# A fused transformer layer on one core: the expert's row fetched by an indirect transfer, two small products made one, every engine's order rearranged

**Profile.** One profiled execution on the slowest core, in us unless ns is written; L12 is line 12 of the kernel. 1 busy time (PEld: TensorE's weight loads), 2 busy tenths in 40 slices (PEclk: granted clock), 3 DMA queues, 4 the chain that ended last, 5 costly groups with the idle time before them and its releaser, 6 DMA issues.

```text
span 1919.0 us, 63488 instructions
## 1 busy us (share of the span) xinstructions
PE 1836.4 (96%) x25286; PEld 1489.1 (78%) x25286; DVE 1629.5 (85%) x4120; ACT 1237.6 (64%) x2514; POOL 1065.0 (56%) x775
## 2 busy tenths in 40 slices
PE   4899999999999999999999999999999999999974
PEld 3688888878888887887888888788888878878762
DVE  5577888888888899888889888888988988898765
ACT  2566676666667666666766666666666676666642
POOL 0455565565565566556556655655655565565522
PEclk7899999999999999999999999999999999999985
DMA  4011122122112112112211211221121121122121
GB/s 145 9 26 37 41 46 46 40 42 44 39 44 44 37 42 44 44 38 46 42 38 44 44 44 38 41 45 40 44 44 39 40 44 44 38 47 43 44 48 28
DMA packets 337972, 83.09 MB, mean 43 GB/s; under 512 B 277007, under 2 KB 336879, under 8 KB 337903
## 3 DMA queue, kind: packets, MB, share of 16 engines
q1 hardware_dynamic: 337902, 82.12, 19.6%
HBM read 48.51 MB, written 33.55 MB: 43 GB/s over the span
## 4 chain that ended last, share of the span: by engine, by line
PE 93%; DVE 4%; POOL 1%; ACT 1%; issue 1%; SPq 0%; DMA 0%; POOLq 0%; ACTq 0%; DVEq 0%
PE pa L439 29%; PE ps L518 6%; PE pa L446 6%; PE pb L418 6%; PE ps L505 6%; PE ps L469 5%; PE ps L476 4%; PE pc L652 3%; PE pc L538 3%; PE pa L418 3%; PE ps L562 3%; PE pb L425 3%; PE pb L610 3%; PE pb L513 2%; PE ps L520 2%; PE pb L430 2%
## 5 line engine op out<-in xcount | busy, mean ns | idle before, releaser
L1106 POOL TENSOR_TENSOR yve<-ymv,eps 128x1 f32<-128x1 f32 x64 | 12.1, 190 | 547.3 <-DVE ymv L1007 547.3
L439 PE MATMUL pa<-wq,xnTs 128*128 128x512 f32 x768 | 213.4, 414 | 0.0
L439 PE MATMUL pa<-wv,y 128*128 128x512 f32 x768 | 210.4, 410 | 1.9 <-ACT kn L782 0.3
L439 PE MATMUL pa<-wk,y 128*128 128x512 f32 x768 | 211.8, 411 | 0.0
L1098 POOL TENSOR_TENSOR rn<-nrg,mhalf 128x16 f32<-128x16 f32 x64 | 203.4, 3177 | 4.2 <-DVE nrg L1055 3.7
L1086 POOL TENSOR_TENSOR rn<-nrg,mhalf 128x16 f32<-128x16 f32 x64 | 186.6, 2915 | 17.7 <-DVE nrg L1033 11.6
L439 PEld LDWEIGHTS pa<-wv,y 128*128 128x128 f32 x768 | 134.8, 188 | 32.3 <-issue 5.4
L1091 POOL TENSOR_TENSOR bd<-vm,pick 128x1024 f32<-128x1024 f32 x64 | 121.9, 1905 | 65.3 <-PE pc L652 61.5
L439 PEld LDWEIGHTS pa<-wq,xnTs 128*128 128x128 f32 x768 | 137.4, 192 | 24.9 <-ACT kcat L736 0.3
L439 PEld LDWEIGHTS pa<-wk,y 128*128 128x128 f32 x768 | 134.7, 188 | 27.8
L1103 POOL TENSOR_TENSOR pr<-pr,rden 128x1056 f32<-128x1056 f32 x64 | 135.9, 2123 | 2.9 <-DVE rden L927 2.9
(11 more groups left out here) (222 smaller groups left out, 5206.1 us busy)
## 6 DMA issues: line engine op xcount, KB each, us to landing
xT<-in_xT SPq DMA_DIRECT2D x64, 128.0 KB, 2.4
x<-in_x SPq DMA_DIRECT2D x64, 128.0 KB, 2.1
x1d<-x SPq DMA_DIRECT2D x64, 128.0 KB, 1.7
kxdr<-kxn SPq DMA_DIRECT2D x64, 128.0 KB, 1.7
vm<-kxdr SPq DMA_DIRECT2D x128, 64.0 KB, 2.8
odr<-o SPq DMA_DIRECT2D x256, 32.0 KB, 2.0
on<-odr SPq DMA_DIRECT2D x64, 128.0 KB, 2.1
xb<-x1d SPq DMA_DIRECT2D x64, 128.0 KB, 2.1
```

The lines of the kernel that those rows point to most:

```text
L439: last = mm(bank, part(lhs(a_, k)), part(rhs(b_, k)), start=(n == 0), stop=(n == 3 * CK - 1))
```

**Timings so far.**

| | before |
|---|---|
| median of the timed runs | 1917.88 us (1917.01 to 1918.57) |
| profiled execution, its own time | 1920.77 us |
| its span (first to last instruction) | 1919.0 us |
| TensorE (PE) busy | 1836.4 us, 96% |
| weight loads (PEld) busy | 1489.1 us, 78% |
| VectorE (DVE) busy | 1629.5 us, 85% |
| ScalarE (ACT) busy | 1237.6 us, 64% |
| GpSimd (POOL) busy | 1065.0 us, 56% |
| DMA | 83.09 MB, 337972 packets, q1's took 19.6% of the 16 engines |
| mean granted TensorE clock | 0.977 of full |

**Computes.**

```python
xf = x.reshape(-1, 256)                                   # 8192 tokens
cluster_scores = xf @ cluster_sigs.T                      # 8 clusters
cluster_idx = argmax(_calibrate(cluster_scores, knots, temperature))
tile_scores = xf @ sigs.T                                 # 64 experts, 8 in a cluster
sel_gates = _calibrate(tile_scores)[own cluster]
tile_idx = cluster_idx * 8 + argmax(sel_gates)
h = gelu(xf @ compress_w1 + compress_b1)                  # 64 wide, exact gelu
comp = tanh(h @ compress_w2 + compress_b2)                # 2 wide
hh = relu(einsum('ni,nig->ng', comp, spline_w1[tile_idx]) + spline_b1[tile_idx])
mag = einsum('ng,ngo->no', hh, spline_w2[tile_idx]) + spline_b2[tile_idx]
y = xf + mag * directions[tile_idx] * output_scale[0]
out = (y - mean(y)) / sqrt(var(y) + 1e-5) * norm_gamma + norm_beta
```

**Modification.** The expert row is fetched by GpSimd: VectorE computes the row number (`slot`, `row`), GpSimd issues one indirect transfer for each tile, which brings 128 rows of 321 numbers from DRAM into `gs`, now double. The one-hot arrays, their transpose, the copy and the product with `gath` are gone. The scores (72 columns) and the first feed-forward layer (64 columns) are one product with the tokens on the rows; the 64 hidden values of two tiles are transposed together, biased and put through gelu, and one product with a block-diagonal `w2b` gives `comp` of both. The orders within a step are new on all five instruction streams, most stages stand one step later against the tile number, the pipeline has 11 instead of 9 steps behind the last tile, and 14 instead of 12 steps are written out ahead of the loop.

```diff
@@ pipeline
-            first, last = 12, T - 2
+            first, last = 14, T - 2
...
-            for i in range(last, T + 9):
+            for i in range(last, T + 11):
@@ TensorE
-                    for k in range(CK):
-                        mm(pb[:, C:C + NS], zT[:, k, :], wsc[:, k, 0:NS],
-                           start=(k == 0), stop=(k == CK - 1), skip_group_check=True)
-                    for k in range(CK):
-                        last = mm(pb[0:CH, C + P:C + 2 * P], wsc[:, k, NS:NS + CH], zT[:, k, :],
-                                  start=(k == 0), stop=(k == CK - 1), skip_group_check=True)
-                    last.then_inc(S("score_mm"), 1)
+                    for k in range(CK):
+                        last = mm(pb[:, C:C + NS + CH], zT[:, k, :], wsc[:, k, :],
+                                  start=(k == 0), stop=(k == CK - 1), skip_group_check=True)
+                    last.then_inc(S("score_mm"), 1)
...
-                    wait(pe, "oh_done", t8)
-                    if p == 0:
-                        for u in range(2):
-                            mm(pb[:, C + P + 2 * u:C + P + 2 * u + 2], hT[:, u, :], w2b[:, :], start=True, stop=True)
-                    nc.tensor.transpose(pb[:, C:C + P], oh[:, :], ident[:, :]).then_inc(S("ohT_mm"), 1)
...
-                    wait(pe, "ohT_done", t8)
-                    mm(pb[:, 0:GATH], ohT[:, :], gath[:, :], start=True, stop=True).then_inc(S("gathered"), 1)
...
+                    if 1 - p == 1:
+                        mm(pb[:, C + P:C + P + 4], hT[:, :], w2b[:, :], start=True, stop=True).then_inc(S("comp_mm"), 2)
...
+                    if p == 1:
+                        nc.tensor.transpose(pb[:, C:C + P], hidn[:, :, :].rearrange("p u h -> p (u h)"), ident[:, :])\
+                            .then_inc(S("hT_mm"), 2)
@@ ScalarE
-                    fn(hT[0:CH, 1 - p, :], pb[0:CH, C + P:C + 2 * P], ACT.Identity, bias=b1[:, :]).then_inc(S("hidden"), 1)
-                    wait(act, "hidden", t7)
-                    if 1 - p == 1:
-                        fn(hT[0:CH, :, :], hT[0:CH, :, :], ACT.Gelu).then_inc(S("gelu_done"), 2)
...
-                    fn(ohT[:, :], pb[0:NT, C:C + P], ACT.Copy).then_inc(S("ohT_done"), 1)
...
-                    fn(gs[:, :], pb[:, 0:GATH], ACT.Copy).then_inc(S("gs_done"), 1)
+                    if 1 - p == 1:
+                        fn(hT[:, :], pb[:, C:C + P], ACT.Gelu, bias=b1[:, :]).then_inc(S("gelu_done"), 2)
...
+                    fn(hidn[:, p, :], pb[:, C + NS:C + NS + CH], ACT.Copy).then_inc(S("hidden"), 1)
@@ VectorE
-                    v.tensor_tensor(oh[:, 0:NT].rearrange("p (c k) -> p c k", k=TPC), bc(chosen[:, p, 0, :], 2, TPC),
-                                    bc(chosen[:, 1 - p, 1, :], 1, NC), ALU.mult).then_inc(S("oh_done"), 1)
+                    v.scalar_tensor_tensor(out=slot[:, p:p + 1], in0=third[:, p, 0:1], scalar=float(TPC),
+                                           in1=third[:, 1 - p, 1:2], op0=ALU.mult, op1=ALU.add).then_inc(S("slot_done"), 1)
+                    wait(dve, "slot_done", t10)
+                    v.tensor_scalar(row[:, p, :], slot[:, p:p + 1], float(NT + TPC), None, ALU.add).then_inc(S("row_done"), 1)
@@ GpSimd
+                if live(i, 10):
+                    wait(pool, "row_done", t10)
+                    g.tensor_tensor(pause[:, :], eps[:, :], eps[:, :], ALU.add)
+                    g.indirect_dma_start(out=gs[:, p, :], out_offset=None, in_=A["gath"],
+                                         in_offset=bass.IndirectOffsetOnAxis(ap=row[:, p, :], axis=0))\
+                        .then_inc(D("gathered", p), 16)
```

More of the change, by code:

```diff
@@ L276, in adaln_attention_ffn @@
         gb = sb("gb", [P, 2, C])
-        gath = sb("gath", [NT, GATH])
-        w2b = sb("w2b", [CH + 1, 2])
-        b1 = sb("b1", [CH, 1])
+        slot = sb("slot", [P, 2])
+        pause = sb("pause", [P, 1])
+        row = sb("row", [P, 2, 1], mybir.dt.uint32)
+        third = sb("third", [P, 2, 2])
+        w2b = sb("w2b", [2 * CH, 4])
+        b1 = sb("b1", [2 * CH, 1])
+        b2 = sb("b2", [P, 2])
         CO = {}
@@ L479, in step @@
             def step(i, p):
[L480 to L488, removed]
-                if live(i, 5):
[L490 to L508, removed]
-                    for k in range(CK):
-                        mm(pb[:, C:C + NS], zT[:, k, :], wsc[:, k, 0:NS],
-                           start=(k == 0), stop=(k == CK - 1), skip_group_check=True)
-                    for k in range(CK):
-                        last = mm(pb[0:CH, C + P:C + 2 * P], wsc[:, k, NS:NS + CH], zT[:, k, :],
-                                  start=(k == 0), stop=(k == CK - 1), skip_group_check=True)
-                    last.then_inc(S("score_mm"), 1)
-                if live(i, 4):
+                t1, t2, t3, t4, t5, t6, t7, t8, t9 = i - 1, i - 2, i - 3, i - 4, i - 5, i - 6, i - 7, i - 8, i - 9
+                if live(i, 5):
                     for r in range(4, HP):
@@ new lines, in step @@
+                if live(i, 3):
+                    wait(pe, "kcat1_done", t3)
+                if live(i, 2):
+                    project(pa[:, 1, :], lambda a, k: xnTs[:, p, a, k, :],
+                            lambda a, k: wq[:, a, k, 1 * 512:2 * 512]).then_inc(S("q1_mm"), 1)
+                if 1 - p == 1:
+                    if live(i, 9):
+                        wait(pe, "comp_done", t9)
+                if live(i, 8):
+                    linear_T(two(pb, C), wo2, om).then_inc(S("zT_mm"), 1)
@@ new lines, in step @@
+                if live(i, 6):
+                    wait_dma(pe, "v2_in", t6, p, 2)
+                    for h in range(2):
+                        last = nc.tensor.transpose(pc[:, h * P:(h + 1) * P], vm[:, p, h * P:(h + 1) * P], ident[:, :])
+                    last.then_inc(S("mix_kT"), 1)
+                if live(i, 2):
+                    wait(pe, "q0_raw", t2)
+                    project(pa[:, 0, :], lambda a, k: y3f[:, p, a, k, 0:P],
+                            lambda a, k: wk[:, a, k, 0 * 512:1 * 512])
+                    wait(pe, "q1_raw", t2)
+                    project(pa[:, 1, :], lambda a, k: y3f[:, p, a, k, 0:P],
+                            lambda a, k: wk[:, a, k, 1 * 512:2 * 512]).then_inc(S("k1_mm"), 1)
@@ new lines, in step @@
+                if live(i, 8):
+                    wait(pe, "zT_done", t8)
+                if live(i, 7):
+                    wait_dma(pe, "on2_in", t7, 1 - p)
+                    to_T(two(pb, 0), on2[:, 1 - p, :]).then_inc(S("omT"), 1)
+                if live(i, 6):
+                    wait(pe, "kT_done", t6)
+                if live(i, 1):
+                    wait(pe, "xn_done", t1)
+                    to_T(two(pa[:, 2, :], 0), xn).then_inc(S("xnT_mm"), 1)
+                if live(i, 6):
@@ L565, in step @@
                 if live(i, 1):
[L566 to L575, removed]
+                    wait(pe, "xnT_done", t1)
+                if live(i, 0):
+                    wait(pe, "xm_done", i)
+                    linear_T(two(pa[:, 2, :], 0), wc, xm).then_inc(S("yT_mm"), 1)
+                if live(i, 6):
+                    wait(pe, "sT_done", t6)
                     for q in range(QG):
@@ L596, in step @@
-                if live(i, 3):
+                if live(i, 2):
+                    wait(pe, "k1_raw", t2)
+                    project(pa[:, 1, :], lambda a, k: y3f[:, p, a, k, 1 * L:1 * L + P],
+                            lambda a, k: wv4[:, a, k, :, 1, :]).then_inc(S("v1_mm"), 1)
+                if live(i, 4):
+                    wait(pe, "pT_done", t4)
+                if live(i, 8):
+                    wait(pe, "scores_done", t8)
+                if live(i, 5):
+                    to_T(two(pb, 0), x1[:, 1 - p, :]).then_inc(S("x1T"), 1)
@@ L617, in step @@
+                if live(i, 2):
+                    wait(pe, "k0_raw", t2)
+                    project(pa[:, 0, :], lambda a, k: y3f[:, p, a, k, 0 * L:0 * L + P],
+                            lambda a, k: wv4[:, a, k, :, 0, :]).then_inc(S("v0_mm"), 1)
+                if live(i, 4):
+                    wait(pe, "oT_done", t4)
+                if live(i, 6):
+                    wait(pe, "a_done", t6)
                     for h in range(2):
@@ L655, in step @@
                     last.then_inc(S("av_mm"), 1)
+                if live(i, 0):
+                    wait(pe, "yT_done", i)
+                    from_T(two(pa[:, 2, :], C), yTf).then_inc(S("y_nat"), 1)
+                if live(i, 2):
+                    wait(pe, "v0_done", t2)
+                    wait(pe, "qn_done", t2)
+                    four(pa[:, 0, :], qn, 0).then_inc(S("qT0_mm"), 1)
+                if live(i, 5):
+                    wait(pe, "kxn_done", t5)
+                if live(i, 2):
+                    four(pa[:, 1, :], qn, 4).then_inc(S("qT1_mm"), 1)
+                if live(i, 8):
+                    if p == 1:
```

(171 more changed lines are left out.)

521 lines of the change are left out of this document (199 added, 322 removed).

**After the run.** New time over old: 0.9558, so faster.

The changed kernel took 1833.32 us (median of 4 runs, 1832.57 to 1834.79); the kernel before, run beside it, 1918.22 us. The ratio is 0.9558, with a 95% interval of 0.9545 to 0.9572: 85 us faster.

The account below looks back on a forecast made before the run. The prediction took TensorE to bound the steady part, busy 298.72 of 300 us. From 1918 us it took 113 for removed work and added 8 for depth and 15 for VectorE: about 1828 us, range 1795 to 1890 us.

Parts of the forecast that it names:

- Removed work: On TensorE: array product, one-hot transpose and merged score products take about 113 us off its stream, 1.75 us a tile.
- Depth: At the pipeline's emptying end, mostly latency: two more steps give back an estimated 8 us.
- VectorE holding TensorE back: VectorE's 24.8 us a tile would be 95% of the new 26 us; its chains now and then delay TensorE, 15 us.
- VectorE's relief from GpSimd's products: VectorE loses time beside GpSimd's large products; the new order may take away some of that 1.7 us a tile.
- The indirect transfer: On GpSimd, which has 40% idle: it adds descriptor work, and the bytes are few; no time was given.
- The way to the slower side: Waits for VectorE or the fetched row on TensorE's path every step, some 2 us, giving 1930 us; chance of slower 0.09.

**Why the prediction was right.**

The main cause of the 85 us: small products left TensorE, which was busy 298.7 of every 300 us before and 299.4 after. With products of that size put back into the changed kernel, its orders and depth untouched, it took 1937.8 us instead of 1833.3, 104.5 us more, and more than the 1918 of the kernel before. Taken out of the old orders alone, they gave 59 us; the new orders, less what their depth costs, gave the rest.

The time came out as forecast, the terms of its sum only in part. Point by point:

- Removed work, said to be 113 us, 1.75 us a tile: the loop's period fell from 28.12 to 26.11 us, 2.01 us a tile or 129 us in 64 tiles, and not for the reason given alone. The sum added busy times of groups, and those overlap: the product with the 321-column array has 55.3 us busy but only 0.73 us a tile, 47 us, on the chain of waits, and the one-hot transpose 19.4 us busy but 0.11 to 0.17 us a tile, 9 us. By the chain the removed products are 1.43 us a tile, 92 us. The other 0.58 us a tile, 37 us, came from where unchanged products now stand, which the forecast did not have: two key projections back to back take 2.80 us where they took 2.99 apart. The new orders with the old work put back had a period of 27.69 us against 28.12.
- Depth, said to cost 8 us: mis-sized. What the span holds beyond 64 periods of the loop grew from 119.3 to 160.3 us, by 41 us; with the old TensorE work put back it grew by 46. Of the 41 us, 11.4 lie ahead of the first tile's attention, which starts one step later (94.4 us against 83.0), and 12.1 behind the last tile's (104.2 us against 92.1). Two more steps are not only a longer end but a longer start as well. No run changed the depth alone, so this is read from the two ends of the traces.
- VectorE holding TensorE back, said to cost 15 us: it cost about nothing; TensorE's idle time in a 300 us window is 0.65 us, less than before. An operation of 1244 ns more in each tile cost 2 us in all. So three terms were off, the saving by 16 us too little, the depth by 33 too little and this one by 15 too much. They cancel to within 2 us, and that is luck: it is why 1828 lies 5 us from 1833.
- VectorE's relief from GpSimd's products, given as possible and without a price: it is real, 25.1 to 23.6 us a tile. In the old orders and at the old depth, with the new TensorE work (and the first layer's result left out of the output), the kernel took 1858.7 us, 59 us less than before, with a period of 27.05 instead of 26.11 us. That 0.94 us a tile, 60 us, is what the new orders secure: some 0.4 us of it are waits of TensorE for VectorE that are gone, the rest the new places of TensorE's own products. The deeper pipeline takes some 36 of the 60 us back. With the old work the orders were not worth their depth (1937.8 us, of which a few us are work put back in excess).
- The indirect transfer: 1.06 us of GpSimd a tile and 0.3 us for the small operation ahead of it, 3.0 us until it lands. VectorE waited for the row 7.8 us in the whole run. It was off the path, as forecast.
- The way to the slower side, a wait of VectorE in every step: not in the changed kernel, but just that happened in the old orders once TensorE's work was gone, at 0.4 us a tile rather than 2 (a period of 27.05 us where 28.12 less the 1.43 of the chain gives 26.69). And a mechanism that the forecast did not have at all would have turned the result: the fetch alone in the old orders took 2092.6 us. TensorE stood 163 us in all at the head of its loop while the instruction queue moved about 9 packets a turn; with 32 tiny instructions ahead of the loop, which only move its code, the packets were gone and the kernel took 1873.4 us.

**What to carry to other kernels.**

When one engine is busy all the time, price what leaves it by the pieces of the chain of waits, not by the busy time of its groups, and read the gain from the period of one instruction that runs once a tile, in a window inside the loop: from first to last run the mean holds the short steps of both ends. What filling and emptying cost is then the span beyond that period times the tiles. Shrinking the bound engine's work brings the next one to light, and its busy share will not say so: 93% on VectorE was the limit in one order and 94% was harmless in another. After any change of a long loop, look at the instruction queue's packets in a steady window; they should be none.

**What the runs showed of the hardware that was not expected.**

- The same loop of TensorE, moved by 32 tiny instructions ahead of it, took 1873.4 us instead of 2092.6. The slow one moved 86 instruction packets of 16 KB between 600 and 1200 us and stood 163.4 us in all at the first product of the loop's body, with the granted clock at 0.50 behind such a stall; the fast one moved none in that window. Which bytes had to be loaded again was not tried.
- A product with 128 rows of weights behind one with 64 rows or fewer pays 0.15 to 0.2 us more than behind another with 128: 1.59 to 1.60 us against 1.40 for six records of a projection, 0.37 against 0.22 us for two transposes. The output product paid as much behind one with 64 columns (1.92 against 1.73). A change of bank alone did not cost it: 1.40 us behind transposes into `pc` too. This was seen in the chains, and not isolated in a run.
- A VectorE operation on 16 numbers a partition took 1045 ns beside GpSimd's product and 165 ns away from it, while a reduction over 1056 numbers took 1232 to 1255 ns in every run, also beside a GpSimd product (in the kernel before it ran from 1018.15 us for 1.24 us, GpSimd's product on the keys from 1018.46 us for 1.90).
